# A two-layer block of attention, retention and routed experts on one core: another order of stages and other queues for the experts' answers

## The edit

The stages come in another order: both heads of batches 0 to 3 stand ahead of retention 1, the second layer-0 mixture comes behind retention 1, the first layer-1 mixture behind retention 2, and the last mixture behind six retentions instead of five. Scatters, gathers and side work are moved to match. In a mixture, the store of the answers is issued by SyncE (five groups behind the load, in the same queue as the loads) instead of ScalarE. In the side work ScalarE takes its part of the group norm and of the routing one step later. The zeros for `rows_in` are written in lots of at most 8 pieces between the batches of the attention, from another source buffer, instead of all ahead of it. The buffers of the normalized rows of batches 4 to 7 have other places, and so the weights of the last load are fetched earlier.

Empty lines and the hunk with the ranks' places are left out.

```diff
--- before.py
+++ after.py
@@ -44,43 +44,42 @@
-ORDER = [("A", (0, 1, 2, 3, 4, 5)), ("M", (0, 0)), ("A", (6, 7)), ("L", 0), ("R", (0,)), ("M", (0, 1)), ("R", (1,)),
-         ("L", 2), ("L", 4), ("R", (2,)), ("L", 6), ("R", (3,)), ("M", (1, 0)), ("R", (4,)), ("M", (1, 1)),
-         ("R", (5, 6, 7))]
-TRANSFERS = [("S", 0, (0, 1, 2, 3)), ("G", 0, (0, 1, 2)), ("S", 0, (4, 5, 6, 7)), ("G", 0, (3, 4, 5, 6, 7)),
-             ("S", 1, (0, 1, 2, 3)), ("S", 1, (4, 5, 6, 7)), ("G", 1, (0, 1, 2, 3, 4, 5, 6, 7))]
...
-NORMED = {("R", 1): [0], ("R", 2): [1], ("R", 4): [2, 3], ("R", 5): [4], ("R", 6): [5], ("R", 7): [6]}
+           1: {(0, 1): ("mask", 1, 3), (1, 1): ("table", 1, 0)},
+           3: {(0, 1): ("mask", 1, 5), (1, 1): ("mask", 1, 6), (2, 1): ("mask", 1, 7), (3, 1): ("table", 1, 1)}}
+NORMED = {("R", 1): [0], ("R", 2): [1], ("R", 3): [2], ("R", 4): [3], ("R", 5): [4], ("R", 6): [5], ("R", 7): [6]}
 free = lambda n: [("free", n)]
-BESIDE = {("R", 0): [*(("S", 0, PER + j) for j in range(PER)), ("G", 0, 2), ("E", 0), ("E", 1), *free(2), ("N", 0, 1)],
-          ("M", (0, 1)): [("N", 0, 0), *free(2), ("G", 0, 3)],
-          ("R", 1): [*free(8), ("G", 0, 4), ("G", 0, 5), ("N", 1, 1)],
-          ("L", 4): [("E", 2), ("E", 3)],
-          ("R", 2): [("G", 0, 6), *(("S", 1, j) for j in range(PER)), ("G", 0, 7), ("N", 1, 0)],
-          ("L", 6): [("E", 4), ("E", 5)],
-          ("R", 3): [("E", 6), ("E", 7), ("N", 2, 1), *free(2), *(("S", 1, PER + j) for j in range(PER))],
-          ("M", (1, 0)): [("N", 2, 0), ("N", 3, 1), ("N", 3, 0)],
-          ("R", 4): [*free(18), ("N", 4, 1), *free(2), ("G", 1, 0)],
-          ("M", (1, 1)): [("N", 4, 0), *free(6), ("G", 1, 1), *free(12), ("G", 1, 2)],
-          ("R", 5): [("G", 1, 3), *free(12), ("G", 1, 4), ("N", 5, 1)],
-          ("R", 6): [("N", 5, 0), *free(4), ("G", 1, 5), *free(6), ("N", 6, 1)],
-          ("R", 7): [("N", 6, 0), ("G", 1, 6), ("G", 1, 7), *free(4), ("N", 7, 1)]}
+BESIDE = {("R", 0): [*(("S", 0, PER + j) for j in range(PER)), ("E", 0), ("E", 1), ("G", 0, 2), ("G", 0, 3), ("N", 0, 1)],
+          ("L", 2): [("E", 2), ("E", 3), ("K", 2)],
+          ("R", 1): [*free(4), *(("S", 1, j) for j in range(PER)), ("N", 0, 0), ("N", 1, 1)],
+          ("M", (0, 1)): [("N", 1, 0)],
+          ("R", 2): [*free(22), ("N", 2, 1)],
+          ("M", (1, 0)): [("N", 2, 0), ("G", 0, 4), ("G", 0, 5), ("G", 0, 6), ("G", 0, 7)],
+          ("L", 4): [("E", 4)],
+          ("L", 6): [("E", 5), ("E", 6), ("E", 7), ("K", 4)],
+          ("R", 3): [*free(10), *(("S", 1, PER + j) for j in range(PER)), ("G", 1, 0)],
+          ("R", 4): [("N", 3, 1), ("N", 3, 0), *free(12), ("N", 4, 1)],
+          ("R", 5): [("N", 4, 0), *free(6), ("G", 1, 1), *free(8), ("N", 5, 1)],
+          ("M", (1, 1)): [("N", 5, 0), ("G", 1, 2), ("G", 1, 3)],
+          ("R", 6): [*free(18), ("G", 1, 4), ("N", 6, 1)],
+          ("R", 7): [("N", 6, 0), *free(4), ("G", 1, 5), *free(9), ("G", 1, 6), ("N", 7, 1), ("G", 1, 7)]}
 def constants():
@@ -189,9 +188,11 @@
         xn0 = sb("xn0", [P, NT, D])
         xTr = [flat(xa), flat(xn0)]
-        xn1 = [sb(f"xn1{i}", [P, NT, D]) for i in range(2)] + [dn1_place[:, i * NT:(i + 1) * NT, :] for i in range(2)]
-        place1 = lambda b: b % 2 + (2 if b in (4, 5) else 0)
+        xn1 = [*(sb(f"xn1{i}", [P, NT, D]) for i in range(2)), xn0, xa]
+        place1 = lambda b: b % 2 + (2 if b >= 6 else 0)
         before1 = lambda b: sum(place1(c) == place1(b) for c in range(b))
+        zeros = flat(gu1)[:, E0 * (2 * F0 + D):]
         sc = [sb(f"sc{i}", [P, HALF, RW]) for i in range(2)]
         wqkv1 = [flat(yk[:, 0, :, :]), flat(yk[:, 1, :, :]), flat(ts)]
         wq_in, wk_in, wqT, wkT, before = [tx[:, i, :] for i in range(5)]
@@ -429,11 +430,11 @@
                 sp.wait_ge(ln_xn[0], NT * (b + 1))
                 sp.dma_start(d_xn[0][b], flat(xn0)).then_inc(xn0_out, 16)
-            def zero_rows(layer, h):
+            def zero_rows(layer, h, begin, end):
                 w = zero_wide[layer]
                 rows = rows_in[layer][h].rearrange("(p r) d -> p (r d)", p=P)
-                for k in range(n_tiles[layer] * RW // w):
-                    sp.dma_start(rows[:, k * w:(k + 1) * w], flat(xn1[0])[:, 0:w]).then_inc(rows_zero[layer], 16)
+                for k in range(begin, min(end, n_tiles[layer] * RW // w)):
+                    sp.dma_start(rows[:, k * w:(k + 1) * w], zeros[:, 0:w]).then_inc(rows_zero[layer], 16)
             def transposed_in(b):
@@ -443,6 +444,10 @@
                 else:
                     sp.wait_ge(xT_ps[0], 2 * B)
                     sp.wait_ge(xn0_out, 16 * B)
+                if b in (3, 4):
+                    sp.wait_ge(xT_ps[1], 2 * B)
+                    sp.wait_ge(xn1_out[(2, 3)[b - 3]], 16)
                 sp.dma_start(xTr[b % 2], d_xT[b]).then_inc(xT_in[b % 2], 16)
             input_of(0)
@@ -453,10 +458,8 @@
             normed_out(1)
             weights(1)
             sp.wait_ge(s_const, 10)
-            zero_rows(0, 0)
+            zero_rows(0, 0, 0, 4)
             weights(2)
-            zero_rows(1, 0)
-            zero_rows(1, 1)
             for kind, k in ORDER:
                 if kind == "A":
                     for b in k:
@@ -464,14 +467,25 @@
                             normed_out(b + 2)
                         if b + 3 < B:
                             input_of(b + 3)
+                        if b == 0:
+                            zero_rows(0, 0, 4, n_tiles[0] * RW)
+                        else:
+                            zero_rows(1, (b - 1) // 4, (b - 1) % 4 * 8, (b - 1) % 4 * 8 + 8)
                         sp.wait_ge(a_od, NT * (b + 1))
                         sp.dma_start(d_s[b], flat(s0[b % 2])).then_inc(s_out[b % 2], 16)
                 elif kind == "M":
                     layer, h = k
                     for i in range(2):
                         sp.wait_ge(sc_sent[i], 16 * HALF * units[k])
-                    for g in range(n_groups[layer]):
+                    for g in range(n_groups[layer] + 5):
                         n = first_group[k] + g
+                        if g >= 5:
+                            m = n - 5
+                            sp.wait_ge(m_y, m + 1)
+                            sp.dma_start(rows_out[layer][h][(g - 5) * GRP * P:(g - 4) * GRP * P, :].rearrange("(t p) d -> p t d", p=P),
+                                         ye[:, m % YE, :].rearrange("p (t d) -> p t d", d=D)).then_inc(e_out[m % YE], 16)
+                        if g >= n_groups[layer]:
+                            continue
                         if n >= XE:
                             sp.wait_ge(m_x, n - XE + 1)
                             sp.wait_ge(m_w, n - XE + 1)
@@ -479,21 +493,20 @@
                                      .rearrange("(t p) d -> p t d", p=P)).then_inc(e_in[n % XE], 16)
                     if k == (0, PARTS - 1):
                         sp.wait_ge(m_d, end_group[k])
+                        sp.wait_ge(rows_zero[1], 16 * PARTS * (n_tiles[1] * RW // zero_wide[1]))
                         weights(3)
+                        weights(4)
                 elif kind == "L":
-                    if k < 4:
-                        transposed_in(k)
                     if k == 0:
+                        transposed_in(0)
                         transposed_in(1)
-                    if k == 4:
-                        sp.wait_ge(xT_ps[1], 2 * 6)
-                        sp.wait_ge(xn1_out[2], 16)
-                        sp.wait_ge(xn1_out[3], 16)
-                        weights(4)
+                    if k == 2:
+                        transposed_in(2)
+                    if k == 6:
+                        transposed_in(3)
                 elif kind == "R":
                     for b in k:
-                        if 2 <= b < B - 1:
+                        if 3 <= b < B - 1:
                             transposed_in(b + 1)
                         for c in NORMED.get((kind, b), ()):
                             sp.wait_ge(g_done, 2 * (c + 1))
@@ -504,7 +517,7 @@
         @block.gpsimd
         def _(pool):
-            nc.gpsimd.memset(xn1[0][:], 0.0).then_inc(s_const, 1)
+            nc.gpsimd.memset(zeros, 0.0).then_inc(s_const, 1)
             nc.gpsimd.memset(ones_h[:], 1.0).then_inc(s_const, 1)
             nc.gpsimd.memset(ones[:], 1.0).then_inc(s_const, 1)
             nc.gpsimd.memset(eps[:], EPS).then_inc(s_const, 1)
@@ -658,15 +671,15 @@
             def normed(b, h):
                 for s in range(5):
-                    if s == 1:
+                    if s == 2:
                         n = 2 * b + 1 - h
                         act.wait_ge(g_var, n + 1)
                         nc.scalar.activation(gstd[:], gvar[:], ACT.Sqrt, bias=sqrt_bias, scale=1.0 / GW).then_inc(g_std, 1)
                     yield
             def route(b):
+                yield
                 router_exp(1, b)
-                yield
                 yield
                 yield
```

(43 more changed lines are left out.)

## The program it belongs to

```python
xn = _layernorm(x, axis=-1)
s = _L0_attn_ref(xn, L0_attn_W_Q, L0_attn_W_K, L0_attn_W_V)
g = _silu(_L0_ffn_ref(xn, ...))          # top 2 of 8 experts, silu(x@gate)*(x@up) @ down
x = x + s * g
xn = _layernorm(x, axis=-1)
s = _L1_attn_ref(xn, ...)                # Q,K,V of 8 heads, rope, silu, A = (Q K^T)*D,
                                         # out = A^T V summed over heads, group norm
g = _silu(_L1_ffn_ref(xn, ...))          # top 4 of 32 experts + z = swiglu(x, Ws1, Ws3, Ws2)
x = x + s * g
```

## Baseline

| | us |
|---|---|
| median of 3 runs | 2035.97 |
| lowest, highest | 2018.4, 2036.18 |
| the profiled execution, its own time | 2028.79 |
| its span in the trace | 2027.0 |

### One profiled run, no edit

The page is one execution under the profiler, slowest core; times in us unless marked ns, Lnnn a source line. Parts: engine busy times, 40 slices in busy tenths (PEclk is TensorE's granted clock), DMA queues, the critical chain, the costliest instruction groups (busy, mean ns, idle before and its releaser), DMA issues.

```text
span 2027.0 us, 33127 instructions
## 1 busy us (share of the span) xinstructions
PE 1706.4 (84%) x11440; PEld 1461.2 (72%) x11440; DVE 1150.7 (57%) x2832; ACT 919.6 (45%) x1605; POOL 1047.1 (52%) x917
## 2 busy tenths in 40 slices
PE   6659997998996888878888678888988788799986
PEld 4447776876786777757776567677877677689876
DVE  4335653545575565636775577655555555556655
ACT  3335562255563345535455433324642235556554
POOL 0000364074277128600377747667877787778730
PEclk9879998998998999978898899999998899899999
DMA  4940123434222554230132113675259873433320
GB/s 154 408 164 32 61 93 101 134 73 119 100 79 71 142 149 104 61 120 27 39 130 83 55 53 105 195 214 153 36 114 212 194 164 71 84 53 65 52 57 11
DMA packets 243776, 219.41 MB, mean 108 GB/s; under 512 B 20768, under 2 KB 213664, under 8 KB 243616
## 3 DMA queue, kind: packets, MB, share of 16 engines
q0 software_dynamic: 64128, 63.75, 15.3%
q1 hardware_dynamic: 93568, 86.43, 14.0%
q10 hardware_dynamic: 85920, 67.12, 10.3%
HBM read 101.34 MB, written 115.88 MB: 107 GB/s over the span
## 4 chain that ended last, share of the span: by engine, by line
PE 33%; POOL 30%; DVE 12%; issue 10%; DMA 6%; ACT 4%; SPq 4%; ACTq 1%; POOLq 0%; DVEq 0%
POOL yk L582 20%; POOL rows_in L548 9%; PE psum L1718 4%; PE psum L1503 3%; PE psum L1708 3%; PE psum L1492 3%; SPq L436 3%; DMA sc<-d_xn 2%; PE psum L1697 2%; DMA yk<-d_z 2%; PE psum L1729 2%; PE psum L1699 2%; PE psum L1698 2%; PE psum L1655 2%; PE psum L1596 1%
## 5 line engine op out<-in xcount | busy, mean ns | idle before, releaser
L582 POOL DMA_INDIRECT yk<-rows_out,slots x384 | 587.1, 1529 | 297.7 <-DMA rows_out<-ye 149.5
L548 POOL DMA_INDIRECT rows_in<-sc,slots x384 | 399.7, 1041 | 117.1 <-issue 87.4
L543 POOL COPY sc<-wk 128x4 f32<-128x4 f32 x96 | 26.5, 276 | 426.8 <-DVE slots L1077 225.6
L1697 PE MATMUL psum<-w_hi,x_hi 128*128 128x512 f32 x384 | 175.0, 456 | 63.1 <-ACT pT L845 51.1
L875 ACT ACTIVATE qT<-psum 128x512 f32<-128x512 f32 x256 | 141.7, 595 | 190.0 <-PE psum L1708 188.7
L1708 PE MATMUL psum<-ident,xT 128*128 128x128 f32 x1024 | 151.4, 291 | 63.7 <-ACT qT L875 34.7
L1360 DVE TENSOR_TENSOR v<-psum,causal 128x512 f32<-128x512 f32 x128 | 88.0, 691 | 200.3 <-PE psum L1718 200.1
L748 ACT COPY xeT<-psum 128x512 f32<-128x512 f32 x116 | 67.8, 584 | 281.3 <-DVE ye L1296 184.9
L1708 PEld LDWEIGHTS psum<-ident,xT 128*128 128x128 f32 x1024 | 122.2, 149 | 93.8 <-issue 51.5
L837 ACT COPY xT<-psum 128x512 f32<-128x512 f32 x256 | 144.6, 590 | 81.4 <-PE psum L1699 75.1
L1503 PE MATMUL psum<-v,pT 128*128 128x128 f32 x1024 | 129.0, 280 | 41.5 <-DVE ret L1195 41.2
(11 more groups left out here) (180 smaller groups left out, 3471.1 us busy)
## 6 DMA issues: line engine op xcount, KB each, us to landing
xe<-rows_in SPq DMA_DIRECT2D x116, 264.0 KB
rows_out<-ye ACTq DMA_DIRECT2D x116, 256.0 KB, 3.3
rows_in<-xn SPq DMA_DIRECT2D x44, 480.0 KB, 12.5
sc<-d_xn POOLq DMA_DIRECT2D x32, 256.0 KB, 3.8
rows_in<-sc,slots POOLq DMA_INDIRECT x384
yk<-rows_out,slots POOLq DMA_INDIRECT x384, 3.4
rows_in<-xn SPq DMA_DIRECT2D x11, 432.0 KB, 7.1
xa<-L_attn_X SPq DMA_DIRECT2D x8, 512.0 KB
```

Source lines behind the costliest of these rows:

```text
L548: nc.gpsimd.indirect_dma_start(rows_in[layer][part_h], bass.IndirectOffsetOnAxis(ap=slots[layer][b][:, j:j + 1], axis=0), sc[i][:, t, :], ...
L582: nc.gpsimd.indirect_dma_start(back_place(layer, b)[:, t, :], None, rows_out[layer][part_of(b)], bass.IndirectOffsetOnAxis(ap=slots[layer] ...
L1697: mm(bank[j % 2], x_hi[:, n % 2, :], w1_hi[:, j // 2, half], start=True, stop=False)
```

## Expected

TensorE's stage list bounds until GpSimd's last gathers take over: 2015 - 38 - 30 - 25 - 247 = 1675 us, plus 284 gives a 1959 us span; predicted 1966 us, range 1932 to 2016, faster by over 1% 0.85.

## On the chip

The edit cost 6.7% of the run time.

The changed kernel takes 2161.13 us (median of 4 runs, 2160.06 to 2172.36), the kernel before 2028.37 us beside it (2018.4 to 2036.18). The ratio is 1.067, 95% interval 1.061 to 1.073. The forecast was 1966 us.

A forecast was written before the change was run, and what follows sets the result against it.

The forecast's parts named there:

- The zeros: In the attention, TensorE's 38.5 us standstill while the next input queues behind all zeros closes with lots: -38 us.
- ScalarE one step later: In retention, TensorE waits 51.1 us for ScalarE's pT, held by side work waiting for VectorE; one step later takes off 30 us.
- The mixtures: TensorE waits 42.2 us for xeT, ScalarE being held by the answers' store; 25 us off, as loads leave one step later.
- The counter case in the forecast: Each mixture step waits for its rows, 1 us more on 116 steps: about 2107 us; slower by over 1% 0.07.
- The new limit at the end: Behind the last mixture GpSimd gathers four batches, 68 us each, 272 us, plus 12 us to the end: 284 us.
- 1675 us: Predicted end of the last mixture: 2015 - 38 - 30 - 25 - 247.
- The two retentions behind it: Retentions left behind the last mixture, 2/3 of 370 us = 247 us, shorter than GpSimd's four gathers of 272 us.

## Afterwards

### Why the prediction was wrong

The main cause of the outcome is the order of two DMA issues on SyncE in the mixtures. With the store of the answers put in front of the load, the load of a group waits until VectorE has finished an older group's answers, and leaves about a step too late (4.10 us after its own waits are over, 0.07 us before the change; medians of the first mixture). TensorE then waits for rows in 60 of the 116 steps, 121.2 us in all against 19.4 us. The four mixtures grew from 448.7 to 564.3 us (+115.6). With only the load moved ahead of the store in the changed kernel, both still on SyncE, the mixtures took 455.2 us and the kernel 2065 instead of 2161 us. With only the stores moved to SyncE in the kernel before, it took 2108 instead of 2021 us.

Point by point:

- **The zeros: -38 us, right.** The forecast took 38 us off for writing the zeros in lots between the batches. TensorE's hole of 38.5 us in the attention is closed, the attention stages are 40.2 us shorter. Done alone on the kernel before, the lots took it from 2025.5 to 1991.4 us, -34 us.
- **ScalarE one step later: -30 us, right in size, its cause not shown.** The retentions' wait for `pT` fell from 51.1 to 20.6 us, and the retentions apart from one new stall are 41.9 us shorter. The step was not run alone, and the stages beside the side work changed too. The same wait fell to 34.0 us in the kernel before when only its stores were moved to SyncE, with no step later, so part of the 30 us may not be the step's.
- **The mixtures: -25 us, wrong in sign; this is the step that failed.** The forecast took 25 us off because ScalarE would no longer wait for the store. It saw that a load would leave about one step later, and took it for a discount on that gain; measured are +115.6 us. What it left out was to compare the delay with the slack. Before, in the first mixture, a load was issued 5.19 us ahead of its use and lands in about 3.3 us (the landing is read in the changed kernel, the trace of the kernel before has none for these loads), so the slack is about 1.9 us by this estimate; a step is 3.50 us. A delay near one step cannot fit. Changed, the use follows 3.73 us after the issue and the step lasts 4.29 us. The counter case in the forecast, 1 us more on each of 116 steps, named the right mechanism and was given too small a chance. That its sum meets the 115.6 us is in part luck: the waits come in about every second step and are longer, and a part is a lower clock.
- **What the late rows cost twice.** In the layer-1 mixtures, where TensorE now waits again and again, its mean granted clock is 0.78 and 0.80, against 0.96 and 0.91 before. 47.0 of the 115.6 us are the same matmuls taking longer (431.3 against 384.3 us, 40.1 us of it in layer 1), 68.6 us are idle time. With the load ahead of the store the busy time is 389.3 us.
- **The gain of 25 us itself was not seen alone.** The wait for ScalarE's `xeT` did fall, from 42.2 to 21.7 us. With the load ahead of the store the mixtures still take 455.2 us, against 448.7 us before; 26.0 us of that are a new stall in the last mixture, where ScalarE waits for a gathered batch, and without it they would be 19.5 us shorter than before. But the first mixture, the only one at the same place of the order, did not gain (68.7 against 68.1 us), and beside the others the side work changed too, so how much the store's move gives stays open. In the new order the stores are better off on SyncE behind the load (455.2 us) than on ScalarE (500.9 us) or on SyncE ahead of the load (564.3 us).
- **The new limit at the end: right.** The forecast put the end 284 us after the last mixture, four gathers of 68 us and 12 us; it came at 2170.6 - 1885.8 = 284.8 us. But the last mixture ended at 1885.8 us instead of 1675 us: 140.6 us of that from the mixtures (115.6 us instead of -25), 65.4 us from the next point. The two retentions behind it, put at 247 us, took 230.6 us and did not bound the end.
- **Missed: a stall of 65.4 us in the sixth retention.** The order of GpSimd's work puts gather 1 of layer 1 behind the last scatter, which ends at 1564.5 us; its rows are there at 1622 us, while ScalarE asks for them at 1554 us, in the middle of the retention. The forecast took retentions as fixed in length and GpSimd as a limit only at the end. The timelines of ScalarE and TensorE in the changed kernel show it:

```profile
1622.26 0.63 ACT L622 ACTIVATE yk<-yk 128x512 f32<-128x512 f32 x1 [68.36 <-DMA yk<-rows_out,slots]
```

```profile
1623.52 1.94 PE L1721 MATMUL psum<-ident,xT 128*128 128x128 f32 x8 [65.38 <-ACT qT L882]
```

  ScalarE stands 68.36 us for a gathered batch, and TensorE behind it for `qT`. Moving only the side work behind this gather into the last mixture gave 7 us (2154 us): the wait went with it. Moving the gather itself ahead of the scatter, where GpSimd idled 100 us, gave 63 us (from 2065 to 2002 us, with the load already ahead of the store).

That SyncE's wait and not the queue is the cause agrees with the Trainium skill. Its page "DMA: Bandwidth & Descriptors", section "Issuing engines are not separate DMA queues", says that DMAs started by different engines run on the same 16 DMA engines and that starting them from several engines saves only the time it takes to issue them. By that rule moving the stores into the loads' queue costs no more than their issue, and the trace agrees: a load lands in 3.4 us when the stores are on ScalarE and in 3.5 us when they are in its own queue, and the issue of a store ahead of a load takes 0.46 us (343.28 to 343.74 us in the changed kernel). The same page, section "Anatomy of one DMA — SWDGE (gpsimd) path", written on GpSimd's DMAs, says in passing of all DMA engines that they do not wait on semaphores and that the issuing sequencer waits before it dispatches. The trace agrees for SyncE: the store appears at 343.28 us, right behind the end of VectorE's `ye` (343.25 us), and the load behind it at 343.74 us.

What stays of the new order: with the load ahead of the store and the late gather ahead of the last scatter the changed kernel took 2002 us, 36 us above the forecast. Its last mixture ended at 1716.5 us, 41.5 us behind the forecast's 1675 us, and its mixtures took 464.3 us instead of the 424 us that a gain of 25 us would give, so what is left of the miss lies again in the mixtures; 29.6 us of it are a stall in the last one, where TensorE waits for `xeT` and ScalarE for the rows of a gather. The old order with the zeros in lots alone took 1991 us. The retentions are 43 us shorter in the first of these two (963.2 against 1006.5 us), but the mixtures are 17 us longer (464.3 against 447.3 us) and the tail behind the last matmul is 41 us longer (54.0 against 13.0 us), where four gathers stand behind two retentions. These two kernels differ in many places, so which placement costs what is not shown.

### What to carry to other kernels

When a DMA is given to another engine's queue, write down the program order of the waits there: a wait ahead of an issue delays it, whatever the queue's bandwidth. Compare the delay with the slack of that transfer, issue to use less issue to landing, before calling it a discount; here a slack of about 1.9 us met a delay near one step of 3.5 us, and putting the load first gave back 96 us. When side work waits for a gather, look for idle time of the engine that gathers and move the gather there, rather than the side work: 63 us against 7 us.

### What the runs showed of the hardware

- Loads of 264 KB and stores of 256 KB through one queue did not slow each other measurably: with both in SyncE's queue and the load ahead, loads landed in 3.5 us and stores in 2.5 us; with the stores in ScalarE's queue, loads took 3.4 us and stores 3.2 us (medians, in the new order of stages).
- In the layer-1 mixtures of the changed kernel TensorE waited for rows in 43 of 80 steps (84 us in all) and was busy 75% and 71% of the time. Its mean granted clock was 0.78 and 0.80, and the same matmuls took 290.5 us instead of 250.4 us before. In the layer-0 mixtures, with waits for rows in 17 of 36 steps but 84% busy, the clock stayed at 0.94. From 1563 to 1623 us, while TensorE stood still in the sixth retention, it was 0.50, the 1.2 GHz level.
- GpSimd's layer-1 gathers of a batch follow each other every 66 to 70 us when nothing holds them up, beside retentions in the kernel before (66.1 to 68.3 us) as in the changed one (66.4 to 69.6 us).
